# A deformable 3x3 convolution: each store of half a block issued in five pieces

## The chip, the cores and the metric

The kernel runs on one core of a Trainium2 chip. The metric is the device time of one execution in microseconds (us).

## The reference

The input x has shape (4, 256, 96, 96), four images of 256 channels, float32. An ordinary 3x3 convolution of x with 27 output channels gives, for each pixel and each of nine taps, two offsets and a mask. Each tap then samples x at its shifted, fractional place (bilinear, zero outside the image), multiplies by the mask, and the nine sampled vectors of 256 channels are contracted with a weight of 256 x 256 x 9. A scale and a bias for each channel and a relu follow. The output has the shape of x.

```
om = conv3x3(x, w_off) + b_off
off_x, off_y, mask = om[:, 0:9], om[:, 9:18], sigmoid(om[:, 18:27])
val = bilinear_sample(x, off_y + ky + gy, off_x + kx + gx) * mask[:, None]
out = einsum('nckhw,ock->nohw', val, w.reshape(256, 256, 9))
out = relu(out * inv + (beta - mean * inv))        # inv = gamma / sqrt(var + eps)
```

## The kernel before

The images are cut into 48 blocks of eight rows (768 pixels), twelve an image. For each image there is a table in device memory, corner_table, whose row for a pixel holds its 256 channels and the difference to the pixel below. A gather (line 405, issued by POOL, an indirect DMA) fetches for 128 pixels and one tap two neighbouring table rows, 4096 bytes a pixel, into one of 18 places of the tile corners. There are 54 gathers a block, 2592 in all. POOL issues one when the place is free (the semaphore `mixed`) and, at the start of an image, when the whole table of that image has been written.

From there DVE interpolates in y (line 599), ACT makes the first product of the interpolation in x (line 444), DVE adds the second (line 608), PE transposes (line 742), ACT copies out of PSUM (line 451), and PE multiplies by the weights (line 755), nine taps into the accumulators acc. Half a block is 384 pixels (GPIX). When its nine taps are summed, `finish_group` on ACT evicts the two accumulators into out_sb[h] (lines 456 and 459, h is the half), of 128 partitions (output channels) x 2 halves of the channels x 384 pixels, and SP stores it (lines 305 and 306). Beside that, the same loop makes the table rows of the block one image ahead (PE transposes rows of x, ACT copies them into trow, DVE makes differences in line 547, SP writes them in line 290) and convolves for the offsets five blocks ahead (line 708).

SP issues every transfer but the gathers, in one written order. For block b, `pass_block` writes the table rows of block b + 12 (it waits for the differences, line 288), stores half 0, loads x for block b + 14 (it waits for the convolution, line 316), stores half 1, and once an image clears the borders of the next table. `store` waits for the eviction (semaphore acc_free, line 298), then for the landing of the store before (stored[0] or stored[1], lines 300 to 303), lets ACT go on with out_free, which stands for the other out_sb, and issues the store. A DMA that has landed has added 16 to its semaphore, one for each of sixteen completions. At setup, the offset weights (27 partitions) and the identity (128 partitions) are loaded on one semaphore, loaded_conv (lines 344 and 345).

Of the kernel before, what the change touches and what calls it, by code (L numbers as in the profile page):

```python
# [11 lines left out]
PIX = ROWS * W  # L12
# [5 lines left out]
GPIX = TRI * P  # L18
GROWS = GPIX // W
BPI = H // ROWS  # L20
BLOCKS = N * BPI
# [6 lines left out]
SLOTS = BPI + 3 - LEAD  # L28
KEPT = 6
FIRST_BUFFERS = 3  # L30
CORNERS = 4
FACTORS = 3
WX1, WY, WX0 = range(FACTORS)
# [38 lines left out]
def build(nc, x, w_off, b_off, w, gamma, beta, mean, var, ident_in, sel_in, grid_in, top_in, out):  # L72
# [8 lines left out]
    with ctx:  # L81
        def sb(name, shape, dt=f32):
            return ctx.enter_context(nc.sbuf_tensor(name, shape, dt))
# [4 lines left out]
        def sem(name):  # L88
            return ctx.enter_context(nc.semaphore(name))
# [29 lines left out]
        breath = sb("breath", [P, 9, 16])  # L119
        corners = sb("corners", [P, RING, TRI, CORNERS * C])  # L120
        val = [sb(f"val{i}", [P, TRI, C]) for i in range(2)]
        val_c = [sb(f"val_c{i}", [P, HALVES, GPIX]) for i in range(2)]
        out_sb = [sb(f"out_sb{i}", [P, HALVES, GPIX]) for i in range(2)]
# [27 lines left out]
        def rows_of(a):  # L151

            return (first_rows[a % FIRST_BUFFERS] if a < BPI else trow)[0:W]

# [20 lines left out]
        differed = sem("differed")  # L175
        table_written = [sem(f"table_written{i}") for i in range(FIRST_BUFFERS)]
        edge_written = sem("edge_written")
# [18 lines left out]
        stored = [sem(f"stored{i}") for i in range(GROUPS)]  # L196
# [52 lines left out]
        out_v = out.rearrange("n (h o) r w -> n o h (r w)", o=P)  # L249
# [3 lines left out]
        def _(sp):  # L253
# [19 lines left out]
            def landed(a):  # L273

                sp.wait_ge(table_written[a % FIRST_BUFFERS], 16 * (a // FIRST_BUFFERS + 1))
                if a % BPI == 0:
# [7 lines left out]
            def write_table(a):  # L284
# [5 lines left out]
                sp.dma_start(t[1:1 + W, i * ROWS + 1:(i + 1) * ROWS + 1, :, :],  # L290
                             rows_of(a)[:, 0:ROWS, :, :]).then_inc(table_written[a % FIRST_BUFFERS], 16)
                if i == 0:
                    sp.dma_start(t[1:1 + W, 0, 1, :], rows_of(a)[:, 0, 0, :]).then_inc(edge_written, 16)

            def store(b, h):

                m, i = divmod(b, BPI)
                sp.wait_ge(acc_free, b * GROUPS + (h + 2))
                sp.sem_inc(let_go, 1)
                if h == 1:  # L300
                    sp.wait_ge(stored[0], b * 16 + 16)
                elif b > 0:
                    sp.wait_ge(stored[1], b * 16)
                sp.sem_inc(out_free, 1)
                sp.dma_start(out_v[m][:, :, i * PIX + h * GPIX:i * PIX + (h + 1) * GPIX],
                             out_sb[h][:, :, :]).then_inc(stored[h], 16)

            def pass_block(b):

                if b + BPI < BLOCKS:  # L310
                    if b > 0:
                        free_rows(b + BPI - 1)
                    write_table(b + BPI)
                store(b, 0)
                if b + BPI + 2 < BLOCKS:
                    sp.wait_ge(z_ready, 2 * (b + LEAD) + 1)
                    sp.sem_inc(let_go, 1)
                    load(b + BPI + 2, x_loaded[b % 2])
                store(b, 1)
                if b % BPI == BPI // 2 and b // BPI + 1 < N:  # L320
                    pad_table(b // BPI + 1)
# [19 lines left out]

            sp.sem_inc(rows_free, FIRST_BUFFERS)
            sp.sem_inc(out_free, 1)
# [25 lines left out]
            for b in range(BLOCKS):  # L369
                pass_block(b)  # L370
            for h in range(GROUPS):
                sp.wait_ge(stored[h], 16 * BLOCKS)
            for k in range(FIRST_BUFFERS):
                sp.wait_ge(table_written[k], 16 * BLOCKS // FIRST_BUFFERS)
            sp.wait_ge(edge_written, 16 * N)
# [5 lines left out]
        def _(pool):  # L381
# [6 lines left out]
            for m in range(N):  # L388
# [4 lines left out]
                for b in range(m * BPI, (m + 1) * BPI):  # L393
                    for par in (b % 2,):
                        pool.wait_ge(cur_ready, b + 1)
                        for s in range(TRIPLES):
                            slot, tap, h = (TRIPLES * par + s) % RING, s % TAPS, s // TAPS
                            if b == 0 and s * TRI * CORNERS * C < RING_ROWS * HALVES * W:
                                pool.wait_ge(z_ready, 2 * min(2 * s + 2, LEAD - 1) + 1)
# [484 lines left out]
```

## Time and profile before

| | |
|---|---|
| median of 3 runs | 3779.83 us (3779.25 to 3782.24) |
| the profiled execution, its own time | 3777.97 us |
| its span, first to last instruction | 3776.2 us |
| mean granted clock of PE, of full speed | 0.993 |

In the profile, the engines are PE (matmul; PEld is its weight load), DVE, ACT, POOL and SP. A q behind the name means the engine's queue of issued instructions. A row of a group gives the line of the kernel, the engine, the operation, what is written <- what is read, and how often (x). q0 carries the gathers, which POOL issues, and q1 what SP issues; q8 and q14 carry instructions and the like. The DMA share is the mean busy time of the core's sixteen DMA engines; records of neighbouring packets may overlap, so it can go above 1.

### The profile page before, as it was taken

The numbers are of one execution on the slowest core, as the hardware profiler recorded it, in microseconds if no ns is written. First come the engines' busy times: TensorE is split into PE (matmuls) and PEld (weight loads), VectorE is DVE, ScalarE is ACT, GpSimd is POOL, SyncE is SP. The second block draws the span as 40 slices with busy tenths as digits, with TensorE's granted clock in tenths as the row PEclk, the third lists the DMA queues.
The fourth block names the chain that finished last, engine by engine and source line by source line (L and its number), as shares of the span: only waits on it lengthen the run. The fifth ranks groups of instructions, "written<-read, shape, count | busy, mean of one in ns | idle before, by whom it ended". The sixth has DMA issues, their size and how long they took to land.

```text
span 3776.2 us, 50932 instructions
## 1 busy us (share of the span) xinstructions
PE 3469.0 (92%) x14806; PEld 2200.6 (58%) x14806; DVE 3188.0 (84%) x8196; ACT 2267.1 (60%) x4237; POOL 2797.3 (74%) x2600
## 2 busy tenths in 40 slices
PE   8799999999999999999899999999999999999888
PEld 6565555555555555555556655555556566555555
DVE  4788888888888888888888888888888988988887
ACT  4566655665566656666556655656566666666555
POOL 0777777777777777777777777777777777777775
PEclk9899999999999999999999999999999999999999
DMA  9999999999999999999999999999999999999997
GB/s 316 407 411 411 411 411 408 410 410 399 409 399 410 409 406 411 400 404 403 409 410 394 410 411 410 411 392 410 411 408 406 410 410 410 405 409 409 400 404 305
DMA packets 455931, 1518.59 MB, mean 402 GB/s; under 512 B 48073, under 2 KB 73673, under 8 KB 455369
## 3 DMA queue, kind: packets, MB, share of 16 engines
q0 software_dynamic: 373248, 1359.12, 90.1%
q1 hardware_dynamic: 82404, 156.20, 11.4%
q8 instruction: 120, 1.97, 0.2%
q14 instruction: 159, 1.30, 0.1%
HBM read 1399.51 MB, written 115.62 MB: 401 GB/s over the span
## 4 chain that ended last, share of the span: by engine, by line
DMA 44%; issue 24%; DVE 15%; POOL 13%; PE 3%; SPq 1%; ACT 0%; POOLq 0%; ACTq 0%; DVEq 0%
DMA corners<-corner_table,idx_cur 44%; POOL corners L405 13%; DVE corners L599 7%; DVE val L608 6%; PE acc L755 2%; DVE trow L547 1%; SPq L266 1%; DVE corners L547 0%; PE vt L742 0%; DMA corner_table<-trow 0%; DMA corner_table<-corners 0%; PE zo L708 0%; DMA corners<-in_x 0%; ACT corners L505 0%; SPq L290 0%
## 5 line engine op out<-in xcount | busy, mean ns | idle before, releaser
L405 POOL DMA_INDIRECT corners<-corner_table,idx_cur x2592 | 2795.3, 1078 | 947.1 <-issue 813.7
L599 DVE SCALAR_TENSOR_TENSOR corners<-corners,wts_cur 128x512 f32<-128x512 f32 x2592 | 1940.6, 749 | 524.0 <-DMA corners<-corner_table,idx_cur 427.4
L755 PE MATMUL acc<-val_c,w_cko 128*128 128x384 f32 x6912 | 2376.6, 488 | 0.9 <-ACT val_c L451 0.9
L444 ACT ACTIVATE val<-corners,wts_cur 128x256 f32<-128x256 f32 x2592 | 1274.5, 507 | 988.6 <-DVE corners L599 982.3
L755 PEld LDWEIGHTS acc<-val_c,w_cko 128*128 128x128 f32 x6912 | 1259.5, 191 | 720.8 <-issue 18.5
L608 DVE SCALAR_TENSOR_TENSOR val<-corners,wts_cur,val 128x256 f32<-128x256 f32 x2592 | 1237.8, 478 | 4.0 <-ACT val L444 3.7
L742 PE MATMUL vt<-ident,val 128*128 128x128 f32 x5184 | 827.4, 280 | 276.4 <-DVE val L608 273.7
L742 PEld LDWEIGHTS vt<-ident,val 128*128 128x128 f32 x5184 | 604.1, 142 | 593.2 <-DVE val L608 397.7
L451 ACT COPY val_c<-vt 128x768 f32<-128x768 f32 x864 | 690.7, 799 | 325.2 <-PE vt L742 324.5
L708 PE MATMUL xt<-xs,woff_c 128*96 128x384 f32 x528 | 204.5, 484 | 0.0
L708 PE MATMUL zo<-xs,woff_c 128*96 128x384 f32 (+3 forms) x560 | 204.5, 464 | 0.0
L614 DVE MEMSET breath<- 128x16 f32 x2137 | 153.9, 72 | 0.0
L708 PEld LDWEIGHTS zo<-xs,woff_c 128*96 128x96 f32 x560 | 87.5, 163 | 64.1 <-issue 41.1
L708 PEld LDWEIGHTS xt<-xs,woff_c 128*96 128x96 f32 x528 | 83.7, 163 | 65.4 <-issue 42.6
L547 DVE TENSOR_TENSOR trow<-trow 96x512 f32<-96x512 f32 x160 | 106.5, 671 | 17.0 <-ACT trow L505 17.0
L456 ACT ACTIVATE out_sb<-acc,bn_bias,bn_scale 128x384 f32<-128x384 f32 x96 | 64.2, 669 | 72.4 <-PE acc L755 71.9
L459 ACT ACTIVATE out_sb<-acc,bn_bias,bn_scale 128x384 f32<-128x384 f32 x96 | 64.5, 672 | 56.7 <-PE acc L755 56.7
L716 PEld LDWEIGHTS zo<-ident,xs 128*96 128x96 f32 x498 | 59.4, 127 | 46.2 <-issue 27.5
L716 PE MATMUL zo<-ident,xs 128*96 128x128 f32 x498 | 77.4, 273 | 0.0
L420 ACT COPY trow<-zo 96x512 f32<-96x512 f32 (+1 forms) x144 | 76.4, 531 | 0.0
L732 PEld LDWEIGHTS zo<-sel,zc 96*128 96x128 f32 x288 | 39.8, 192 | 14.0 <-issue 7.7
L732 PEld LDWEIGHTS xt<-sel,zc 96*128 96x128 f32 x264 | 36.5, 192 | 11.7
(84 smaller groups left out, 640.1 us busy)
## 6 DMA issues: line engine op xcount, KB each, us to landing
corner_table<-trow SPq DMA_DIRECT2D x40, 1536.0 KB, 14.8
corners<-corner_table,idx_cur POOLq DMA_INDIRECT x2592, 16.4
out<-out_sb SPq DMA_DIRECT2D x96, 384.0 KB, 8.9
xs<-in_x SPq DMA_DIRECT2D x80, 384.0 KB, 8.3
corner_table<-corners SPq DMA_DIRECT2D x8, 1536.0 KB, 9.6
xs<-in_x SPq DMA_DIRECT2D x4, 672.0 KB, 8.8
corners<-in_x SPq DMA_DIRECT2D x3, 768.0 KB, 6.4
trow<-in_L_conv_w SPq DMA_DIRECT2D x2, 1152.0 KB, 13.1
```

What stands on the lines that cost most here:

```text
L405: nc.gpsimd.indirect_dma_start(out=corners[:, slot, j, :], out_offset=None, in_=tables[m], in_offset=bass.IndirectOffsetOnAxis(ap=idx_cur[ ...
L420: nc.scalar.copy(rows_of(a)[:, 2 * v:2 * v + rows, 0, :], bank[0:W, 0:rows, :]).then_inc(xt_free, 1)
L444: nc.scalar.activation(val[s % 2][:, j, :], corners[:, slot, j, 0:C], ACT.Copy, scale=wts_cur[par][:, col:col + 1]).then_inc(product, 1)
L451: nc.scalar.copy(val_c[s % 2][:, :, :], vt[s % 2][:, :, 0:GPIX]).then_inc(evicted, 1)
L547: nc.vector.tensor_tensor(rows[:, 2 * u:2 * u + 2, 1, :], rows[:, 2 * u + 1:2 * u + 3, 0, :], rows[:, 2 * u:2 * u + 2, 0, :], ALU.subtract ...
L599: nc.vector.scalar_tensor_tensor(rows[:, :, 0, :], rows[:, :, 1, :], wts_cur[par][:, col:col + 1], rows[:, :, 0, :], ALU.mult, ALU.add).th ...
L608: nc.vector.scalar_tensor_tensor(val[s % 2][:, j, :], corners[:, slot, j, 2 * C:3 * C], wts_cur[par][:, col:col + 1], val[s % 2][:, j, :], ...
L614: nc.vector.memset(breath[:, k, :], 0.0)
L708: mm = nc.tensor.matmul(bank[0:3 * DXP, at:at + count], woff_c[:, half * 3 + ky, :], rows, start=(k == 0), stop=(k == HALVES * 3 - 1 and n ...
L716: return nc.tensor.transpose(out, row, ident[:, :])
L742: mm = nc.tensor.transpose(vt[s % 2][:, half, j * P:(j + 1) * P], val[s % 2][:, j, half * P:(half + 1) * P], ident[:, :])
L755: mm = nc.tensor.matmul(acc[oh][:, 0:GPIX], w_cko[:, half * TAPS + tap, oh * P:(oh + 1) * P], val_c[s % 2][:, half, :], start=(tap == 0 an ...
```

## The change

`store` issues five transfers in place of one: partitions 0 to 111, and then 112 to 115, 116 to 119, 120 to 123 and 124 to 127. All five add 16 to the same semaphore stored[h], so what is waited for is five times as much. The data, the buffers and all else stay as they are.

```diff
--- before.py
+++ after.py
@@ -28,6 +28,7 @@
 SLOTS = BPI + 3 - LEAD
 KEPT = 6
 FIRST_BUFFERS = 3
+PARTS = ((0, 112), (112, 116), (116, 120), (120, 124), (124, 128))
 CORNERS = 4
 FACTORS = 3
 WX1, WY, WX0 = range(FACTORS)
@@ -298,12 +299,13 @@
                 sp.wait_ge(acc_free, b * GROUPS + (h + 2))
                 sp.sem_inc(let_go, 1)
                 if h == 1:
-                    sp.wait_ge(stored[0], b * 16 + 16)
+                    sp.wait_ge(stored[0], 16 * len(PARTS) * (b + 1))
                 elif b > 0:
-                    sp.wait_ge(stored[1], b * 16)
+                    sp.wait_ge(stored[1], 16 * len(PARTS) * b)
                 sp.sem_inc(out_free, 1)
-                sp.dma_start(out_v[m][:, :, i * PIX + h * GPIX:i * PIX + (h + 1) * GPIX],
-                             out_sb[h][:, :, :]).then_inc(stored[h], 16)
+                for o, end in PARTS:
+                    sp.dma_start(out_v[m][o:end, :, i * PIX + h * GPIX:i * PIX + (h + 1) * GPIX],
+                                 out_sb[h][o:end, :, :]).then_inc(stored[h], 16)
 
             def pass_block(b):
 
@@ -369,7 +371,7 @@
             for b in range(BLOCKS):
                 pass_block(b)
             for h in range(GROUPS):
-                sp.wait_ge(stored[h], 16 * BLOCKS)
+                sp.wait_ge(stored[h], 16 * len(PARTS) * BLOCKS)
             for k in range(FIRST_BUFFERS):
                 sp.wait_ge(table_written[k], 16 * BLOCKS // FIRST_BUFFERS)
             sp.wait_ge(edge_written, 16 * N)
```

## Rows read from the trace of the kernel before

**Rows 1.** The page, part 1: busy us (share of the span) of each engine.

```profile
span 3776.2 us, 50932 instructions
...
PE 3469.0 (92%) x14806; PEld 2200.6 (58%) x14806; DVE 3188.0 (84%) x8196; ACT 2267.1 (60%) x4237; POOL 2797.3 (74%) x2600
```

**Rows 2.** The page, part 4: the chain that ended last, by engine and line.

```profile
DMA 44%; issue 24%; DVE 15%; POOL 13%; PE 3%; SPq 1%; ACT 0%; POOLq 0%; ACTq 0%; DVEq 0%
DMA corners<-corner_table,idx_cur 44%; POOL corners L405 13%; DVE corners L599 7%; DVE val L608 6%; PE acc L755 2%; DVE trow L547 1%; SPq L266 1%; DVE corners L547 0%; PE vt L742 0%; DMA corner_table<-trow 0%; DMA corner_table<-corners 0%; PE zo L708 0%; DMA corners<-in_x 0%; ACT corners L505 0%; SPq L290 0%
```

**Rows 3.** The page, parts 2 and 3: packets, and each queue's share of sixteen engines.

```profile
DMA packets 455931, 1518.59 MB, mean 402 GB/s; under 512 B 48073, under 2 KB 73673, under 8 KB 455369
...
q0 software_dynamic: 373248, 1359.12, 90.1%
q1 hardware_dynamic: 82404, 156.20, 11.4%
q8 instruction: 120, 1.97, 0.2%
q14 instruction: 159, 1.30, 0.1%
```

**Rows 4.** DMA queues in the stretch 3000 to 3100 us.

```profile
q0 software_dynamic: 10908, 39.72, 99.3%
q1 hardware_dynamic: 816, 1.18, 3.2%
q8 instruction: 3, 0.05, 0.2%
q14 instruction: 4, 0.03, 0.1%
```

**Rows 5.** Busy time by stage; last columns: PE clock, DMA share, GB/s.

```profile
core 0: us, PE busy (x) PEld busy (x) DVE busy (x) ACT busy (x) POOL busy (x), PEclk, DMA share, GB/s
0.00:160.00 160.00, 127.86 (x663) 92.21 (x664) 92.05 (x232) 81.72 (x167) 51.68 (x55) 0.90 0.98 352
160.00:500.00 340.00, 313.59 (x1329) 197.69 (x1328) 285.57 (x739) 203.61 (x381) 266.21 (x243) 0.99 1.03 411
...
2000.00:2500.00 500.00, 463.28 (x1978) 293.40 (x1977) 426.03 (x1096) 303.00 (x567) 384.62 (x347) 1.00 1.02 404
...
3000.00:3500.00 500.00, 473.69 (x1968) 297.55 (x1967) 449.32 (x1151) 307.07 (x572) 372.72 (x376) 1.00 1.03 409
3500.00:3776.00 276.00, 238.72 (x953) 144.85 (x951) 232.80 (x588) 156.90 (x282) 181.75 (x184) 0.99 0.93 369
...
3000.00:3100.00 100.00, 94.93 (x394) 59.41 (x393) 89.63 (x228) 60.93 (x115) 76.27 (x76) 1.00 1.03 410
3700.00:3776.00 76.00, 62.70 (x254) 37.99 (x252) 55.97 (x132) 40.22 (x71) 33.80 (x35) 0.99 0.71 281
```

**Rows 6.** Line 405, the gathers: durations in ns, and time to landing.

```profile
L405 POOL DMA_INDIRECT corners<-corner_table,idx_cur x2592: 932/972/3456, 96.3 to 3743.7; - x200
...
DMA to landing us min/median/max: 8.7/16.4/20.8
```

**Rows 7.** Waits of DVE for gathers: us in total, times, longest.

```profile
DVE corners L599 <- DMA corners<-corner_table,idx_cur: 427.4, 649, 13.1
```

**Rows 8.** The page, part 6: DMA issues, KB each, median us to landing.

```profile
corner_table<-trow SPq DMA_DIRECT2D x40, 1536.0 KB, 14.8
corners<-corner_table,idx_cur POOLq DMA_INDIRECT x2592, 16.4
out<-out_sb SPq DMA_DIRECT2D x96, 384.0 KB, 8.9
...
corners<-in_L_conv_w_off SPq DMA_DIRECT2D x1, 243.0 KB
...
ident<-in_ident SPq DMA_DIRECT2D x1, 64.0 KB
...
sel<-in_sel SPq DMA_DIRECT2D x1, 10.1 KB, 6.2
...
bn<-in_L_conv_gamma SPq DMA_DIRECT2D x1, 1.0 KB, 4.3
```

**Rows 9.** Tile out_sb: evictions and stores, ns min/median/max, and time to landing.

```profile
L459 ACT ACTIVATE out_sb<-acc,bn_bias,bn_scale x96: 670/672/677, 151.7 to 3772.4; 128x384 f32<-128x384 f32 x96
L305 SPq DMA_DIRECT2D out<-out_sb x96: 372/395/2182, 156.3 to 3773.3; - x96
its engine sat idle before it (us, times) until:
  PE acc L755: 128.6, 178
...
DMA to landing us min/median/max: 2.4/8.9/19.1
```

**Rows 10.** SP's issues between 1980 and 2080 us: start, us, engine, line.

```profile
1981.33 0.40 SPq L305 DMA_DIRECT2D out<-out_sb  x1
2018.84 0.33 SPq L290 DMA_DIRECT2D corner_table<-trow  x1
...
2019.93 2.18 SPq L305 DMA_DIRECT2D out<-out_sb  x1
2039.03 0.84 SPq L266 DMA_DIRECT2D xs<-in_x  x2
2058.97 0.40 SPq L305 DMA_DIRECT2D out<-out_sb  x1
```

**Rows 11.** Waits in SP's queue: us in total, times, longest.

```profile
SPq L299 <- ACT out_sb L459: 1646.4, 60, 37.6
SPq L289 <- DVE trow L547: 1358.8, 40, 59.9
SPq L317 <- PE zo L708: 571.8, 34, 19.1
...
SPq L377 <- DMA out<-out_sb: 1.8, 1, 1.8
```

**Rows 12.** Timeline of the end: last eviction and last store.

```profile
3772.41 0.67 ACT L459 ACTIVATE out_sb<-acc,bn_bias,bn_scale 128x384 f32<-128x384 f32 x1 [0.62 <-PE acc L755]
3773.27 0.37 SPq L305 DMA_DIRECT2D out<-out_sb  x1
```

## The prediction

> **What bounds the kernel now.** I read the engines' busy shares first. PE is at 92%, DVE at 84%, POOL at 74%, ACT at 60% [rows 1]. The reader is to see that none of them is full, and that the highest, PE, is modelled from pipelined matmuls. Next I read the chain that ended last: 44% of it is the flight of a gather, corners<-corner_table, and only 3% is PE [rows 2]. Something keeps gathers in flight. The DMA lines say what: the two large queues together took 90.1% + 11.4% and the two small ones 0.3%, 101.8% of sixteen engines' time, and 1518.59 MB went over in 3776.2 us at 402 GB/s [rows 3]. A sum above 100% means that neighbouring packets of one engine overlap a little in the records, so I need the level that means "full". The stretch from 3000 to 3100 us has almost nothing but gathers in it: 99.3% + 3.2% + 0.3% = 102.8% [rows 4]. The table by stage gives 1.03 in that stretch and the same 1.03 in six of the seven stretches between 160 and 3500 us, at 405 to 411 GB/s, and 1.02 at 404 GB/s in the seventh; the first, the last and the seventh of them are shown [rows 5]. I read 1.03 as all sixteen DMA engines busy without a pause.
>
> The other side agrees. A gather needs 8.7 us at least and 16.4 us in the median from issue to landing, and POOL issues the next after 1.46 us (3776.2 / 2592), so about eleven are under way at any time [rows 6]. DVE stood waiting for a gather for 427.4 us [rows 7]. So the DMA engines have work queued all the time, and the time of the kernel is the time that the most loaded one needs for its share. A gather counts as landed when its last engine has finished, so the slowest engine, not the mean one, sets the pace.
>
> **The change, part by part.** The bytes stay the same: 96 stores of 384 KB of 1024 bytes, 37.75 MB [rows 8]. What changes is how a store is cut. Four things follow.
>
> *Issue on SP.* One issue takes 0.395 us in the median and 2.182 us at worst [rows 9]. Four more cost 1.6 us (8.7 us at worst) a store. SP issues the two stores of a block 38 to 39 us apart, and between them only a table write and a load of x [rows 10]. It waited 1646.4 us for the second eviction of L459, 1358.8 us for table rows and 571.8 us for the convolution [rows 11]. Behind a store in SP's order stand a load that is needed two blocks later and a table write. The last table write of an image is what POOL waits for at the image's end, but SP itself waits for its rows, 1358.8 / 40 = 34 us a time, so 1.6 us ahead of it are hidden. Cost nothing; with that cover gone it would be 96 x 1.6 = 154 us, which is why these waits matter.
>
> *The wait for the landing of the store before.* It now wants all five pieces. A store lands 8.9 us after its issue in the median and 19.1 us at most [rows 9]; with 1.6 us of issue on top that is 21 us, less than the 38 us to the next store [rows 10]. No cost.
>
> *The end.* The last store is issued at 3773.27 us, 0.19 us after its eviction ended, and SP then waits for it, 1.8 us in the record [rows 11, 12]. The last small piece leaves 4 x 0.395 = 1.6 us later but carries 12 KB and not 384 KB; it cannot gain, and it can lose 1.6 us. I take 1.2 us.
>
> *The load of each engine.* This is the term that matters. The first piece has 112 partitions, which is 16 x 7: seven partitions an engine where there were eight. A piece of four partitions cannot be dealt over sixteen engines by partitions. Rows of before bear on that only faintly: the view gives a landing where each issue was completed sixteen times, and it has one for transfers of 128 and 96 partitions, down to the 1.0 KB ones, but none for the two that share a semaphore, the identity and the offset weights of 27 partitions [rows 8]. So a count that sixteen doesn't divide seems to go to fewer engines. I take it that a piece of four goes to four engines, a partition each, and each time to the same four. Then four engines carry 7 + 4 = 11 partitions of each store and twelve carry 7.
>
> The Trainium skill ("DMA: Bandwidth & Descriptors", section "Why a DMA increments its semaphore by 16 and not by 1") states this outright: the number of engines is the largest up to 16 that divides the slowest dimension, and a transfer issued from SP on fewer than 16 uses the lowest-numbered ones. By that rule the four are always the same; no row of before shows which they are.
>
> The price: an engine now carries 37.75 / 16 = 2.36 MB of stores. A full engine moves 410 / 16 = 25.6 GB/s [rows 5], so that is 92 us of its time. Three partitions more are 3/8 of it, 34.6 us; one fewer is 1/8, 11.5 us. A dearer rate is that of the hardware queue as a whole: 11.4% of 3776.2 us is 430 us an engine for 156.20 / 16 = 9.76 MB, 44.1 us a MB [rows 3], which gives 39 us more and 13 us less. Nearest are the records of full engines, as the packets overlap there as they will after, so I take 34.6, and 39 as the upper end. Completions are small beside either.
>
> *What room the four have.* Against the full level of 1.028, the whole span is 101.8%, 1.0% short, 37 us for a mean engine [rows 3, 4]. The first 160 us at 0.98 account for 7.5 us of that, and the last 276 us at 0.93 for 26, nearly all of them after 3700 us, where the queue drains (0.71 over 76 us) [rows 5]. That leaves 3 us in the 3340 between. Taken stretch by stretch with each figure rounded unkindly it is more: a 1.03 may be 1.025, 0.3% short, 8 us over 2840 us, and the one 1.02 may be 1.015, 6 us over 500. So a mean engine pauses 3 to 15 us in there. I take 8 us. The four would need 34.6 us each, 138 engine-us together; 8 us on sixteen engines are 128. So they could take the added load for nothing only if nearly all of the pause in the chip lay on just those four.
>
> **Sum.** 34.6 - 8 + 1.2 = 27.8 us. The profiled span is 3776.2 us and becomes 3804; 1.8 us lie around it (3777.97), and the median of the runs is another 1.9 us higher (3779.83), so I forecast 3807.5 us, +0.74%. Its own range goes from 34.6 - 15 = +20 (3800) to 39 + 1.6 = +41 us (3821).
>
> **Rivals.**
> *A: the four become the bound* (the forecast): 3807, slower.
>
> *B: the slowest engine is one of the twelve, and the four have room.* For it: the landing of a gather varies from 8.7 to 20.8 us [rows 6], which it would if one engine lags; the mean share can't show a lone laggard. Against it: the pause that the others would then show is small, 3 to 15 us. The gain is at most the 11.5 us that are taken off, less 1.2 us at the end: 3769.5 us, faster. It decides where each of the four has more than 34.6 us of pause now; below that it turns into A.
>
> The Trainium skill ("DMA: Bandwidth & Descriptors", section "Latency and other measured facts") says that engines 7 and 15 are usually slower than the rest, and gives the ring of GpSimd's descriptors as its best guess for the cause. [...]
>
> *C: nothing.* Either the small pieces are spread over all engines after all (then every engine carries 8 partitions as before and only completions are added), or the limit is common to the engines, 411 GB/s in all, and a lighter engine's share falls to a heavier one. For it: the plateau at 410 to 411 GB/s in full stretches [rows 5]; but sixteen equal engines at their own limit look the same. 3779.8 + 1.2 = 3781 us.
>
> *D: the stores come late.* Five issues and a longer wait hold up the let-go of out_sb, and ACT stalls in L456, with PE behind it. ACT's idle time ahead of the two evictions is 128.6 us in all and all of it is for PE [rows 9], so stores are not on the path now. It decides if a store takes more than 38 us. With 2 us at each of 96 stores it would be 3972 us; I give it next to nothing.
>
> **Chances.** A 0.60, B 0.20, C 0.18, D 0.02. What this kernel's measurement can tell from no change is about 0.2%, 7.6 us. B and its half-way cases are faster, C is the same, A and D are slower, with a little of A (a pause near its upper end) falling into the same: faster 0.20, same 0.19, slower 0.61. The range takes B in at its full gain and A up to its own upper end nearly: 3769 to 3820 us.
>
> **What would show it.** If A holds, the DMA share by stage falls from 1.03 to about 1.02 (twelve engines then have 46 us less to do than the four, 46 x 12 / 16 = 35 us of 3804, 0.9%), GB/s in the plateau fall from 410 to about 407, DVE waits longer for gathers than 427.4 us, POOL's issues are held up more, and the landing of a gather stays near 16.4 us or grows. The stores' row shows x480, with issues of about 0.4 us, and no longer sixteen completions for each. If B holds, GB/s rise to 412 or more and DVE waits less. If C holds, the plateau is unchanged with a store row of 480. A wait of ACT L456 or L459 for SP would speak for D. The forecast is wrong above all if "1.03 is full" is wrong, that is if packets are recorded as busy while their engine waits for something else: then the four may have room that no row shows.

## The result, and the profile after

The changed kernel takes 3813.06 us in the median of 4 runs (3807.79 to 3816.07), against 3780.07 us before (3779.25 to 3782.24, 4 runs). The ratio is 1.0085, with a 95% interval of 1.0074 to 1.0097: 33 us slower. The forecast was 3807.5 us, with 3769 to 3820 as its range.

The profiled execution has a span of 3811.0 us, 34.8 us more than before [rows 1]. First the page's DMA lines and its rows of issues:

```profile
span 3811.0 us, 51316 instructions
...
DMA packets 457470, 1518.62 MB, mean 398 GB/s; under 512 B 49609, under 2 KB 75209, under 8 KB 456905
...
q0 software_dynamic: 373248, 1359.12, 89.5%
q1 hardware_dynamic: 83940, 156.20, 11.5%
...
corner_table<-trow SPq DMA_DIRECT2D x40, 1536.0 KB, 14.6
corners<-corner_table,idx_cur POOLq DMA_INDIRECT x2592, 16.4
out<-out_sb SPq DMA_DIRECT2D x96, 336.0 KB
...
out<-out_sb SPq DMA_DIRECT2D x384, 12.0 KB
```

The same bytes moved (1518.62 MB, 1518.59 before) in more time, at 398 GB/s instead of 402 [rows 3]. The packets of q1 tell how the pieces were dealt. A whole store is 256 rows of data and 16 completions. The first piece is 224 rows and 16 completions. So 82404 - 96 x 272 + 96 x 240 + 384 x (8 + k) = 83940 gives k = 4: each small piece has four completions, read as one from each of four engines. Its semaphore still rises by 16, as the waits for 16 a piece came through. The rows of the stores have no landing any more, not even that of the first piece with its sixteen completions, which shares its semaphore with the small ones. So a missing landing says nothing of a transfer's own completions: the identity, of 128 partitions, had none before either [rows 8], beside the offset weights of 27.

The table by stage, with the same columns as before:

```profile
160.00:500.00 340.00, 310.29 (x1309) 195.41 (x1308) 281.65 (x726) 200.60 (x375) 266.78 (x240) 0.98 1.03 408
500.00:1000.00 500.00, 459.20 (x1969) 291.00 (x1968) 422.09 (x1091) 302.90 (x566) 390.75 (x347) 1.00 1.02 404
...
1500.00:2000.00 500.00, 457.70 (x1940) 288.70 (x1939) 418.62 (x1080) 297.49 (x556) 381.49 (x342) 0.99 1.02 402
2000.00:2500.00 500.00, 461.03 (x1977) 292.09 (x1976) 423.80 (x1092) 303.08 (x568) 384.34 (x347) 1.00 1.02 404
...
3000.00:3500.00 500.00, 471.33 (x1968) 296.95 (x1967) 446.48 (x1144) 306.23 (x572) 374.27 (x376) 1.00 1.02 405
3500.00:3811.00 311.00, 266.63 (x1064) 161.53 (x1062) 260.91 (x660) 175.57 (x316) 204.56 (x208) 0.99 0.93 368
```

It had 1.03 and 405 to 411 GB/s in six of seven stretches [rows 5]; now it is 1.02 and 402 to 405 from 500 us on. The two stretches left out, from 1000 and from 2500 us, read 1.02 as well, at 403 and 402 GB/s. The loss is spread over the kernel. The last stretch is as before, 0.93. Who waits, in us in total, times and longest, and the gathers:

```profile
DVE corners L601 <- DMA corners<-corner_table,idx_cur: 462.8, 714, 16.8
...
POOL corners L407 <- issue: 838.0, 2341, 95.5
POOL corners L407 <- DVE val L610: 111.2, 251, 6.4
```

```profile
L407 POOL DMA_INDIRECT corners<-corner_table,idx_cur x2592: 932/974/3457, 98.0 to 3777.1; - x200
...
DMA to landing us min/median/max: 6.3/16.4/21.0
```

DVE waited 462.8 us for gathers, 35.4 us more than before [rows 7]: as much as the span grew (34.8 us). The landing of a gather is 16.4 us in the median, as before [rows 6], so about as many are under way. That some engines take longer for their share fits this, but no row here tells engines apart. POOL's waits for a free place of corners (behind DVE's L610) shrank by 22 us, and its idle time without a releaser in the view grew by 24 us. These are its rows of before:

```profile
POOL corners L405 <- issue: 813.7, 2276, 93.8
POOL corners L405 <- DVE val L608: 133.4, 316, 6.7
```

SP's queue, its waits and the end:

```profile
1999.92 1.82 SPq L307 DMA_DIRECT2D out<-out_sb  x5
2037.78 0.32 SPq L291 DMA_DIRECT2D corner_table<-trow  x1
...
2038.86 8.02 SPq L307 DMA_DIRECT2D out<-out_sb  x5
...
2077.91 2.03 SPq L307 DMA_DIRECT2D out<-out_sb  x5
```

```profile
SPq L300 <- ACT out_sb L461: 1611.6, 60, 36.3
SPq L290 <- DVE trow L549: 1322.7, 40, 59.2
SPq L319 <- PE zo L710: 452.3, 34, 17.5
...
SPq L379 <- DMA out<-out_sb: 1.2, 1, 1.2
```

```profile
L307 SPq DMA_DIRECT2D out<-out_sb x480: 254/322/2828, 155.2 to 3808.8; - x160
...
  PE acc L757: 129.9, 180
```

```profile
3806.24 0.67 ACT L461 ACTIVATE out_sb<-acc,bn_bias,bn_scale 128x384 f32<-128x384 f32 x1 [0.62 <-PE acc L757]
3807.09 2.00 SPq L307 DMA_DIRECT2D out<-out_sb  x5
```

Five issues take 1.8 to 2.0 us here, and 8.02 us where they stand right behind a table write; a single store behind one took 2.18 us [rows 10]. SP had this time to spare: its three long waits shrank by 34.8 us (evictions), 36.1 us (table rows) and 119.5 us (convolution) [rows 11]. ACT's idle time ahead of the evictions is 129.9 us and all of it for PE, 128.6 before [rows 9], so no store held anyone up. At the end the issues begin 0.18 us after the eviction, as before [rows 12], and the span ends 3.9 us after the first of them, against 2.9 before: 1.0 us, of the 1.2 that were forecast.

### The profile page after: what moved, and what is told of

Same layout as the page of the kernel before. It is cut to its first block, busy times and chain, and to the rows that moved or that the text cites. A ratio compares the mean times of both kernels' runs of the same rounds, so it can differ in the third digit from the quotient of the medians.

```text
span 3811.0 us, 51316 instructions
## 1 busy us (share of the span) xinstructions
PE 3474.5 (91%) x14806; PEld 2201.2 (58%) x14806; DVE 3191.5 (84%) x8196; ACT 2269.1 (60%) x4237; POOL 2828.8 (74%) x2600
## 2 busy tenths in 40 slices
DMA packets 457470, 1518.62 MB, mean 398 GB/s; under 512 B 49609, under 2 KB 75209, under 8 KB 456905
## 3 DMA queue, kind: packets, MB, share of 16 engines
q1 hardware_dynamic: 83940, 156.20, 11.5%
## 4 chain that ended last, share of the span: by engine, by line
DMA 40%; issue 26%; POOL 18%; DVE 12%; PE 3%; SPq 1%; ACT 0%; POOLq 0%; ACTq 0%; DVEq 0%
DMA corners<-corner_table,idx_cur 39%; POOL corners L407 18%; DVE corners L601 6%; DVE val L610 4%; PE acc L757 2%; DVE trow L549 1%; SPq L267 1%; PE vt L744 0%; DMA corner_table<-trow 0%; DMA corner_table<-corners 0%; DVE corners L549 0%; PE zo L710 0%; PE xt L710 0%; DMA corners<-in_x 0%; SPq L291 0%
## 5 line engine op out<-in xcount | busy, mean ns | idle before, releaser
L407 POOL DMA_INDIRECT corners<-corner_table,idx_cur x2592 | 2826.8, 1091 | 949.2 <-issue 838.0
L601 DVE SCALAR_TENSOR_TENSOR corners<-corners,wts_cur 128x512 f32<-128x512 f32 x2592 | 1940.9, 749 | 556.8 <-DMA corners<-corner_table,idx_cur 462.8
L610 DVE SCALAR_TENSOR_TENSOR val<-corners,wts_cur,val 128x256 f32<-128x256 f32 x2592 | 1238.0, 478 | 4.5 <-ACT val L446 4.3
L718 PEld LDWEIGHTS zo<-ident,xs 128*96 128x96 f32 x498 | 59.4, 127 | 46.3 <-issue 27.8
## 6 DMA issues: line engine op xcount, KB each, us to landing
corners<-corner_table,idx_cur POOLq DMA_INDIRECT x2592, 16.4
```

What stands on the lines that cost most here:

```text
L407: nc.gpsimd.indirect_dma_start(out=corners[:, slot, j, :], out_offset=None, in_=tables[m], in_offset=bass.IndirectOffsetOnAxis(ap=idx_cur[ ...
L601: nc.vector.scalar_tensor_tensor(rows[:, :, 0, :], rows[:, :, 1, :], wts_cur[par][:, col:col + 1], rows[:, :, 0, :], ALU.mult, ALU.add).th ...
L610: nc.vector.scalar_tensor_tensor(val[s % 2][:, j, :], corners[:, slot, j, 2 * C:3 * C], wts_cur[par][:, col:col + 1], val[s % 2][:, j, :], ...
L718: return nc.tensor.transpose(out, row, ident[:, :])
```

## The experiments

Theory LOAD: an engine that carries more of each store sets the pace of all gathers. Its rivals are COUNT (more transfers, more completions, a longer wait) and CUT (seven partitions an engine in the first piece). All pieces below are the tuple PARTS of the changed kernel; ratios are to the kernel before on the same chip, with 95% intervals. Not all runs were on the same chip, so a comparison across runs goes by these ratios.

**Two pieces, the load even.**

```diff
-PARTS = ((0, 112), (112, 116), (116, 120), (120, 124), (124, 128))
+PARTS = ((0, 112), (112, 128))
```

> Two pieces, of 112 and of 16 partitions; if sixteen engines share each, an engine carries 7 + 1 = 8 partitions of a store as before. Theory LOAD (four engines carry 11 partitions in the changed kernel and set the pace): no change, ratio 1.000 (3780 us), within 0.1%. Rival CUT (seven partitions an engine, a first piece of 112, is itself the cost): as slow as the changed kernel, about 1.008 (3812 us). Rival COUNT (each further transfer costs 33 / 4 = 8 us over the kernel): 1.002 (3788 us).

Measured: 3783.09 us against 3781.29, ratio 1.0004 (0.9995 to 1.0013). CUT is out: the first piece is that of the changed kernel. Its q1 packets are 83940, the same number as in the changed kernel, with 16 completions for each of 96 further pieces: an equal count of packets, evenly dealt, costs at most 5 us by the interval, not 33.

**Five pieces, the load even.**

```diff
+PARTS = ((0, 64), (64, 80), (80, 96), (96, 112), (112, 128))
```

> Five pieces as in the changed kernel, but of 64, 16, 16, 16 and 16 partitions, so that each engine carries 4 + 1 + 1 + 1 + 1 = 8. LOAD: 1.000 (3780 us), at most 1.001. COUNT (five issues, five completions and a wait for all five are the cost): 1.0085 (3812 us). CUT: 1.000, as nothing is cut at 112.

Measured: 3781.64 us, ratio 1.0004 (0.9995 to 1.0013). COUNT is out. As many issues as in the changed kernel and 6144 more completions than before (q1 in its page below; 96 x 4 x 16), and it waits for five landings too.

```profile
DMA packets 462078, 1518.64 MB, mean 402 GB/s; under 512 B 54217, under 2 KB 79817, under 8 KB 461513
...
q1 hardware_dynamic: 88548, 156.22, 11.5%
...
out<-out_sb SPq DMA_DIRECT2D x96, 192.0 KB, 11.5
out<-out_sb SPq DMA_DIRECT2D x384, 48.0 KB, 12.3
```

**Twice the shift: 96 partitions and eight pieces of 4.**

```diff
+PARTS = ((0, 96), (96, 100), (100, 104), (104, 108), (108, 112), (112, 116), (116, 120), (120, 124), (124, 128))
```

> 96 partitions and then eight pieces of 4: four engines carry 6 + 8 = 14, twelve carry 6. LOAD: six partitions more in place of three, 6/8 of 92 us = 69 us a loaded engine instead of 34.6, less the room of at most 8 us: 3776 + 61 to 69, ratio 1.017 to 1.019 (3843 to 3850 us). COUNT: eight further transfers at 8 us are 66 us too, 1.017, so this run tells LOAD from CUT (unchanged at about 1.008) and not from COUNT; the run with five even pieces does that.

Measured: 3842.38 us, ratio 1.0165 (1.0151 to 1.0178), 61 to 62 us more: a little under LOAD's 1.017 to 1.019, and near twice the 33 us of three partitions. This run and the changed kernel also say that the pieces go to the same four engines each time: if they went round the sixteen, four pieces and eight would both be dealt evenly.

**One partition more on eight engines: 112 and two pieces of 8.**

```diff
+PARTS = ((0, 112), (112, 120), (120, 128))
```

> 112 partitions and two pieces of 8. If a piece of 8 goes to eight engines, eight carry 7 + 2 = 9 and eight carry 7. LOAD: one partition more is 11.5 us; if the engine that was the slowest before is among those eight, all of it shows: 1.003 (3791 us); if it is not, the room of up to 8 us takes most of it: 1.001 (3783 us). If pieces of 8 went to the same four engines (two partitions each), these would carry 11: 1.0085 (3812 us). COUNT: 2 x 8 = 16 us, 1.004 (3796 us).

Measured: 3791.57 us, ratio 1.0029 (1.0017 to 1.0041), 11 us. Its q1 packets are 83940 = 82404 - 96 x 272 + 96 x 240 + 192 x (16 + k) with k = 8, so a piece of 8 goes to eight engines. All of one partition shows. There was no room of 8 us on the slowest of these eight.

**The changed kernel's cut in every third store.** Here and in the next one `store` picks the pieces by b and h, and the waits add up what has been issued so far.

```diff
-                for o, end in PARTS:
+                for o, end in (PARTS if (2 * b + h) % 3 == 0 else ((0, 128),)):
```

> The cut of the changed kernel in every third store only, the others whole: the four engines carry one partition more a store in the mean, twelve carry a third less. Measured so far: 3 partitions more cost 33 us, 6 cost 62, and one more on eight engines 11. Theory EQUAL (no engine had room before, each partition more on the most loaded one costs its 10.4 to 11 us from the first on): 1.0029 (3792 us). Rival ROOM (the four had some 8 us of room, and the slowest engine is another): 1.001 (3784 us) or less.

Measured: 3789.81 us, ratio 1.0024 (1.0013 to 1.0036), 9 us. Nearer to EQUAL (1.0029) than to ROOM, whose 1.001 is outside the interval. One, three and six partitions more on the four cost 9, 33 and 62 us: 9 to 11 us a partition, with no free stretch at the start as wide as 8 us.

**One engine relieved: 120 and 8 in every fourth store.**

```diff
+                for o, end in (((0, 120), (120, 128)) if (2 * b + h) % 4 == 0 else ((0, 128),)):
```

> In every fourth store, 120 partitions and a piece of 8; if 120 is dealt to fifteen engines and 8 to eight, one engine carries two partitions a store less in the mean (23 us), eight carry a quarter more (2.9 us), seven the same. If that one engine alone had been the slowest, with the others some way ahead: about 0.999 (3776 us). EQUAL: 1.0007 (3784 us).

Measured: 3784.73 us, ratio 1.0010 (1.0001 to 1.0019). Its q1 packets are 82572, 168 more than before, 24 x (15 + 8 - 16), which fits 120 partitions on fifteen engines and 8 on eight. The engine left out by the 120 wasn't alone in being the slowest; the eight that got a quarter of a partition more cost the 3 us that EQUAL expected (3.6 by the medians).

**Leave the twelve out: eight pieces of 4, and nothing else stored.**

```diff
+PARTS = ((0, 4), (4, 8), (8, 12), (12, 16), (16, 20), (20, 24), (24, 28), (28, 32))
```

> Leaves out three quarters of the output: only partitions 0 to 31 of a store are written, in eight pieces of 4, so that the four engines carry 8 partitions as before and the twelve carry none of the stores (92 us less). LOAD with one of the four at the limit before: no change, 1.000 (3780 us), though 28 MB less are moved. If the limit before was an engine of the twelve, the time falls by the room of the four, to 0.998 (3772 us) or lower. If what limits is the sum of all bytes: 28.3 MB at 410 GB/s is 69 us, 0.982 (3711 us).

Measured: 3776.19 us against 3781.10, ratio 0.9996 (0.9987 to 1.0005). 28 MB less are moved and twelve engines have 92 us less to do, and the kernel is within 5 us of where it was.

**The same partitions, dealt evenly.**

```diff
+PARTS = ((0, 32),)
```

> Leaves out the same three quarters of the output: partitions 0 to 31 in one piece, two partitions on each of sixteen engines, six fewer than before. LOAD: 6 x 10.4 to 11.5 us = 62 to 69 us less, unless DVE or PE becomes the bound on the way: 0.982 to 0.984 (3711 to 3719 us). A theory of the sum of bytes says the same, so only the pair with the run before this one tells them apart.

Measured: 3713.38 us, ratio 0.9823 (0.9810 to 0.9836), 68 us less, 11.3 us a partition. The pair settles that the sum of bytes is not what counts: the pages give 1490.32 and 1490.27 MB, and the spans are 3773.2 and 3713.3 us. Nor do the eight issues make the difference, as the run with pieces of one below has eight too and takes 3713 us. First the page of the run on four engines, then that of the even one:

```profile
DMA packets 439040, 1490.32 MB, mean 395 GB/s; under 512 B 49609, under 2 KB 56777, under 8 KB 438473
...
q1 hardware_dynamic: 65508, 127.89, 9.6%
```

```profile
DMA packets 437499, 1490.27 MB, mean 401 GB/s; under 512 B 48073, under 2 KB 55241, under 8 KB 436937
...
q1 hardware_dynamic: 63972, 127.89, 9.6%
```

In the table by stage of the run on four engines, twelve of sixteen engines have 2.4% less to do, and the mean share is still this:

```profile
2000.00:2500.00 500.00, 462.95 (x1974) 293.31 (x1973) 425.17 (x1095) 301.85 (x565) 385.74 (x345) 0.99 1.01 396
3000.00:3500.00 500.00, 474.20 (x1973) 298.53 (x1972) 449.36 (x1155) 307.61 (x572) 375.21 (x379) 1.00 1.02 401
```

So a mean share of 1.01 or 1.02 is compatible with twelve engines that pause and four that never do.

**Fewer engines: pieces of one, then pieces of two.**

```diff
+PARTS = tuple((p, p + 1) for p in range(8))
```

> Leaves out fifteen sixteenths of the output: only partitions 0 to 7 of a store are written, in eight pieces of one partition, so that one engine carries 8 partitions as before and fifteen carry none. Measured so far: with four engines carrying theirs 3776 us (0.9996), with none keeping more than two partitions 3713. Theory ANY (every engine is at its limit, a single one with its full load sets the pace for all): 0.998 to 1.000 (3772 to 3780 us). Rival PARTICULAR (one engine of the four was the slowest and the rest had room, and it is not the one that these pieces go to): the time falls by that room, up to the 92 us of the others, to 0.99 or lower. SUM of bytes: 35.4 MB less, 86 us, 0.977.

```diff
+PARTS = tuple((p, p + 2) for p in range(0, 16, 2))
```

> Leaves out seven eighths of the output: partitions 0 to 15 in eight pieces of two, two engines with 8 partitions as before, fourteen with none. ANY: as with one engine or up to 4 us more, as the slower of two sets the pace: 0.998 to 1.000. PARTICULAR: if it lies above the run with one engine and at 1.000, the slowest is the second engine; if both are low, it is one of the other two of the four.

Measured: 3712.67 us (0.9822, 0.9806 to 0.9837) with pieces of one and 3750.88 us (0.9927, 0.9912 to 0.9941) with pieces of two. Both fall below ANY's 0.998. The packets explain the first (page of the run with pieces of one):

```profile
DMA packets 432896, 1483.24 MB, mean 400 GB/s; under 512 B 48073, under 2 KB 50633, under 8 KB 432329
...
q1 hardware_dynamic: 59364, 120.81, 9.1%
```

and the same line of the run with pieces of two:

```profile
q1 hardware_dynamic: 60900, 123.17, 9.4%
```

59364 is 82404 - 96 x 272 + 768 x 4: a piece of one partition has four packets, two rows of data and two completions. It went to two engines and not to one, by its completions; the two rows are the two halves of the channels. So the first run put half the load on two engines, and the second, with 60900 = 56292 + 768 x 6, the full 8 partitions on two. That run is the informative one: two engines with their full load hold the kernel at 3751 (0.9927), four of them hold it at 3776 (0.9996, on another chip). Either these two were some 28 us ahead of the other two (PAIR AHEAD), or they ran faster because fourteen others had little to do (SHARED). The run with half their load fits 28 us of room too: 3780 - 28 - 4 x 11 = 3708 us, where no room would give 3736.

**Load that pair alone.**

```diff
+PARTS = ((0, 112), (112, 114), (114, 116), (116, 118), (118, 120), (120, 122), (122, 124), (124, 126), (126, 128))
```

> 112 partitions and eight pieces of two: by the packets of the last two runs a piece of two goes to two engines and completes twice, so two engines carry 7 + 8 = 15 partitions (7 more than before) and fourteen carry 7. Theory PAIR AHEAD (of the four engines, these two had some 26 to 30 us of room, as 3751 us against 3776 to 3780 suggests): 3780 + 7 x 11 - 28 = 3829 us, 1.013. Theory SHARED (no engine had room, and the two only ran faster in the runs before because the other fourteen had less to do): 7 x 10.4 to 11 us more, 3853 to 3857 us, 1.0195 to 1.020.

```diff
+                for o, end in (PARTS if (2 * b + h) % 4 == 0 else ((0, 128),)):
```

> The same cut in every fourth store, the others whole: two engines carry 1.75 partitions a store more in the mean (19 us), fourteen a quarter less (2.8 us). PAIR AHEAD: the room takes the 19 us and the slowest engine has 2.8 us less to do: 0.9993 (3777 us), faster than both kernels if at all. SHARED: 1.005 (3799 us).

Measured: 3830.49 us (1.0122, 1.0104 to 1.0141) in every store and 3778.21 us (0.9990, 0.9981 to 0.9999) in every fourth. Both are PAIR AHEAD's numbers (3829 and 3777 us); SHARED's 1.0195 and 1.005 are far outside. Seven partitions more on two engines cost 49 us, six more on four cost 62. The second is the only cut that came out below the kernel before. At 3 us, with an interval that ends at 0.9999, it is a change of the size that the forecast called undecidable, and no version that stores the whole output beats the kernel before by more.

The first run rules out less than its expectation says. In it the fourteen again carry eight partitions fewer than the pair, 7 beside 15, as they carried 0 beside 8 in the run before. What falls is that the pair ran faster because the others moved few bytes. A second reading of SHARED is left: a gather waits less for two late engines than for four or sixteen, because they are fewer. It gives 3751 + 7 x 11 = 3828 us, the same as PAIR AHEAD. Two things speak against it. In every fourth store the pair is only two partitions above the rest, and its 19 us still cost nothing. And the step from two loaded engines to four is some 25 us, while the step from four to all sixteen is at most 5. Neither is a proof: that the pair is ahead is the reading that fits best, and it is not shown.

## Why the prediction came out

**Bound.** "The time of the kernel is the time that the most loaded one needs for its share" fits every run, if two of the engines have some 28 us of room. The pair of runs that store the same quarter of the output shows that the share of an engine counts and not the sum: 3776 us on four engines and 3713 evenly.

**Issue on SP and the wait for the landing before: no cost.** Right: five even pieces are at 1.0004 (at most 1.0013), and SP's three long waits shrank by 190 us together, more than the 117 us that the issues took more by their medians (480 x 0.322 - 96 x 0.395). The issues were 0.32 us in the median and not 0.395, and up to 2.8 us.

**The end, 1.2 us.** 1.0 us in the profile.

**Four engines, the same each time.** Right, and shown by the count of completions, k = 4, and by the size of the loss with four pieces and with eight. Its first ground was weaker than it read: of the two transfers without a landing one has 128 partitions, and a missing landing doesn't say which transfer on a semaphore completes fewer times. The Trainium skill ("DMA: Bandwidth & Descriptors", section "Why a DMA increments its semaphore by 16 and not by 1") says that the slowest dimension with more than one element counts; the completions in the traces agree for 120, 112, 16, 8, 4 and 2 partitions, and for a piece of one partition, where the two halves become that dimension and there are two completions. That these are the lowest-numbered engines no run here shows.

**Price, 34.6 us for three partitions.** Slightly too high: a partition cost 10.4 us (six more on four engines), 11 (one more on eight) and 11.3 (six fewer on all), against 11.5 forecast, so three are 31 to 34.

**Room of 8 us.** This is the term that was mis-sized. The forecast took the mean pause of all engines for that of the four. What counts is the least room among the four, and that was 0 to 5 us: the first partition on the four cost 9 us, the first on eight engines 11 us, and the run with only the four loaded stayed within 5 us. The errors of the price and of the room have opposite signs: 31 to 34, less 0 to 5, plus 1.0, is 27 to 35 us beside 33 measured and 27.8 forecast. So the forecast came as near as it did in part by luck.

**Rival B** (the slowest is one of the twelve, and the four have room) fell, though half of its condition was there: two of the four behaved as if they had some 28 us of room, worked out from 3779.8 - 3750.9 and again from 3781.4 + 7 x 11 - 3830.5, though the second number comes out by either reading above. Two engines with 28 us are 56 of the 128 engine-us that the forecast's mean of 8 us allowed, so the rows did not exclude it; they could not show where it lay. The rule of the Trainium skill on engines 7 and 15 ("DMA: Bandwidth & Descriptors", section "Latency and other measured facts") that they are usually slower would be B's condition, and B's time was 3769.5 us. No row numbers the engines; what the runs show is that relieving the one engine that a piece of 120 leaves out gained nothing (1.0010), and that an engine of the four is within 5 us of the slowest. **Rival C** (a limit common to all, or pieces spread evenly) fell with the pair on a quarter of the output. **Rival D** fell with the five even pieces.

**What would show it.** The share fell from 1.03 to 1.02 and GB/s by 0 to 7 a stretch, where 3 were forecast, and DVE's wait grew by 35.4 us. That POOL's issues would be held up more isn't borne out: its waits for a free place fell by 22 us, and the 24 us that its idle time grew elsewhere have no releaser in the view. The stores' rows were two, x96 and x384, and not one of x480.

**Open.** Which engine is the slowest, and how close the slowest of the other twelve is to it: four loaded engines gave 0.9996 with an interval up to 1.0005. Whether the pair is ahead, or two loaded engines are waited for less than four, isn't settled, and neither is why. That the two engines of the small pieces are two of the same four is taken from how the loads add up (28 us of room both with pieces at partitions 0 to 15 and at 112 to 127), and no row names them.

## What to carry to other kernels

When the DMA engines are full, count what each of them gets, not what all of them move: in this kernel every piece whose partitions sixteen doesn't divide was carried by fewer engines, and the completions in the packet count say by how many. A mean busy share can hide this: it read 1.01 to 1.02 with twelve engines that had 2.4% less to do. A run that leaves out all but one group's part of a transfer finds the group that counts. The cuts whose pieces were dealt over all sixteen, two and five a store, cost nothing that shows.

## What the runs showed of the hardware

With all sixteen DMA engines at a mean share of 1.03, one partition more a store (295 KB over the kernel) on four or eight engines cost 9 to 11 us. Two engines behaved as if they had some 28 us (0.7% of the kernel) more room than the slowest. A transfer of one partition with two rows completes twice (59364 packets). Five issues a store in place of one, evenly dealt, with 6144 further completions, cost at most 5 us by the interval (1.0004, to 1.0013).
